# A two-layer graph kernel: the adjacency in quarters of a tile through a ring of six, where halves went through a ring of three

### What is the reference?

```python
# x: (8192, 128) float32, adj: (8192, 8192) int32, bernoulli(0.000488)
h = relu(layernorm(x))
hw = h @ W
e = leaky_relu(hw @ a[:128] + (hw @ a[128:]).T, 0.01)
x = x + elu(softmax(where(adj > 0, e, -1e12), axis=1) @ hw)

h = relu(layernorm(x))
Qn, Kn = cos_normalize(h @ Wq.T), cos_normalize(h @ Wk.T)
att = softmax(where(adj > 0, Kn @ Qn.T, -9e15), axis=1)
x = x + 0.5 * where(adj.sum(1) > 0, att @ h, h) + 0.5 * h
```

### What does the change do?

The parts of a tile become four, of 2048 columns (1 MB), and the places of the ring six, so the ring keeps its size. Loads, ScalarE's passes and TensorE's groups of matmuls go by quarters, with a semaphore step each; the matmuls themselves stay as they are, four to a quarter where there were eight to a half. Each call for one half becomes two calls for quarters at the same place in the order of each engine.

```diff
-HALF = N // 2
-RING = 3
+PARTS = 4
+HALF = N // PARTS
+RING = 6
...
-        entries = sb("entries", [P, T, 2])
+        entries = sb("entries", [P, T, PARTS])
...
             def load_half(i):
 
-                if i < 2 * T:
-                    t, h = i // 2, i % 2
+                if i < PARTS * T:
+                    t, h = i // PARTS, i % PARTS
                     after(sp, bits_ready, i - RING + 1)
                     after(sp, halves_added, i - RING + 1)
                     sp.dma_start(wide[:, i % RING], tiles(adj, t, t + 1)[:, 0, h * HALF:(h + 1) * HALF]) \
...
             for g in range(GROUPS):
                 store_h(g, g % 2)
-                if g % 2 and g // 2 < RING + 4:
-                    load_half(g // 2)
+                if g % 2 and g < RING + 8:
+                    load_half(g - 1)
+                    load_half(g)
 
             def step(s, par):
                 if s > 1:
-                    load_half(2 * s + RING)
-                    load_half(2 * s + RING + 1)
+                    for q in range(PARTS):
+                        load_half(PARTS * s + RING + q)
...
-            pool.wait_ge(bits_ready, 2 * T)
-            pool.wait_ge(halves_added, 2 * T)
+            pool.wait_ge(bits_ready, PARTS * T)
+            pool.wait_ge(halves_added, PARTS * T)
...
             def add_half(t, par, h):
 
-                i = 2 * t + h
+                i = PARTS * t + h
...
                 if g % 2:
-                    add_half(g // 4 - FREE // 4, g // 4 % 2, g // 2 % 2)
+                    for q in range(2):
+                        add_half(g // 4 - FREE // 4, g // 4 % 2, g // 2 % 2 * 2 + q)
...
                 if new:
                     add_half(s, par, 0)
+                    add_half(s, par, 1)
...
                 if new:
-                    add_half(s, par, 1)
+                    add_half(s, par, 2)
+                    add_half(s, par, 3)
...
             def spread_bits(t, par, h):
 
-                i = 2 * t + h
+                i = PARTS * t + h
                 after(pe, adj_loaded[i % RING], i // RING * 16 + 16)
                 if h == 0:
                     after(pe, searched, t - 1)
-                for k in range(BITS // 2):
-                    last = nc.tensor.matmul(words[par], planes[:, h * BITS // 2 + k],
+                for k in range(BITS // PARTS):
+                    last = nc.tensor.matmul(words[par], planes[:, h * BITS // PARTS + k],
                                             low_byte[:, i % RING, k * WORDS:(k + 1) * WORDS],
-                                            start=(h == 0 and k == 0), stop=(h == 1 and k == BITS // 2 - 1))
+                                            start=(h == 0 and k == 0),
+                                            stop=(h == PARTS - 1 and k == BITS // PARTS - 1))
                 last.then_inc(bits_ready, 1)
...
                 if new:
                     spread_bits(s, par, 0)
+                    spread_bits(s, par, 1)
...
                 if new:
-                    spread_bits(s, par, 1)
+                    spread_bits(s, par, 2)
+                    spread_bits(s, par, 3)
...
                 if lag(1):
-                    after(dve, bits_ready, 2 * s)
+                    after(dve, bits_ready, PARTS * s)
```

More of the change, by code:

```diff
@@ L1068, in _ @@
                 if g % 2:
-                    spread_bits(g // 4 - FREE // 4, g // 4 % 2, g // 2 % 2)
+                    for q in range(2):
+                        spread_bits(g // 4 - FREE // 4, g // 4 % 2, g // 2 % 2 * 2 + q)
             project(GROUPS - 1, (GROUPS - 1) % 2)
```

### Where does the old version spend its time?

One profiled execution on the slowest core, in us unless ns is written; L12 is line 12 of the kernel. 1 busy time (PEld: TensorE's weight loads), 2 busy tenths in 40 slices (PEclk: granted clock), 3 DMA queues, 4 the chain that ended last, 5 costly groups with the idle time before them and its releaser, 6 DMA issues.

```text
span 1162.0 us, 18898 instructions
## 1 busy us (share of the span) xinstructions
PE 838.2 (72%) x4112; PEld 554.9 (48%) x4112; DVE 818.0 (70%) x5660; ACT 857.0 (74%) x1569; POOL 718.6 (62%) x742
## 2 busy tenths in 40 slices
PE   4756778777777887777877877788743667777766
PEld 3533344444444544444444444444523566666665
DVE  5536677787777787777767767777743467887786
ACT  3777788888888898888888888888332357677674
POOL 3213354555454546777777777777767777777774
PEclk9988787888788878878787788787556689899997
DMA  5887999999999999999999999998112222222232
GB/s 203 311 293 289 420 413 384 392 401 379 396 397 389 397 386 388 395 376 394 383 402 388 387 378 386 393 400 338 46 45 63 63 67 71 69 71 73 69 70 53
DMA packets 54706, 325.82 MB, mean 280 GB/s; under 512 B 15065, under 2 KB 23691, under 8 KB 38228
## 3 DMA queue, kind: packets, MB, share of 16 engines
q1 hardware_dynamic: 34132, 285.69, 61.7%
q0 software_dynamic: 20480, 39.16, 12.5%
HBM read 316.08 MB, written 12.85 MB: 283 GB/s over the span
## 4 chain that ended last, share of the span: by engine, by line
DMA 36%; PE 19%; POOL 14%; issue 12%; DVE 11%; ACT 7%; POOLq 0%; SPq 0%; DVEq 0%; ACTq 0%
DMA room<-in_adj 31%; POOL room L816 12%; PE bank L1056 8%; ACT summed_half L939 5%; DMA room<-rows,edge_node 3%; PE bank L1097 3%; PE bank L1134 2%; PE bank L1142 2%; POOL G L822 1%; PE bank L1040 1%; DMA G<-rows,gather_at 1%; DVE room L1496 1%; PE bank L1093 1%; DVE top L1208 1%; ACT room L902 1%
## 5 line engine op out<-in xcount | busy, mean ns | idle before, releaser
L939 ACT ACTIVATE summed_half<-room 128x4096 uint8<-128x4096 int32 x128 | 462.7, 3615 | 83.0 <-DMA room<-in_adj 78.3
L822 POOL DMA_INDIRECT G<-rows,gather_at x320 | 325.1, 1016 | 186.7 <-issue 128.8
L816 POOL DMA_INDIRECT room<-rows,edge_node x320 | 312.5, 976 | 98.0 <-issue 91.9
L1056 PE MATMUL bank<-room,planes 128*128 128x512 fp8e5 x1024 | 333.5, 481 | 7.6 <-DMA room<-in_adj 7.5
L1056 PEld LDWEIGHTS bank<-room,planes 128*128 128x128 fp8e5 x1024 | 118.2, 116 | 195.2 <-issue 124.0
L1134 PE MATMUL bank<-H,away 128*128 (+1 forms) x640 | 98.9, 308 | 79.1 <-DVE away L1251 78.7
L921 ACT ACTIVATE away<-edge_mid,neg_mid 128x256 f32<-128x256 f32 (+1 forms) x256 | 127.8, 547 | 14.7 <-DVE neg_mid L1361 6.8
L1134 PEld LDWEIGHTS bank<-H,away 128*128 128x128 f32 x640 | 86.3, 213 | 91.1 <-issue 69.0
L1496 DVE CUSTOM_DVE_ANT_0 room<-bank,room 128x128 f32<-128x128 f32 x320 | 72.9, 287 | 75.5 <-DMA room<-rows,edge_node 65.3
L1105 PEld LDWEIGHTS bank<-G,collect 128*128 128x128 f32 x640 | 95.7, 226 | 61.4 <-DVE collect L1258 57.3
L1258 DVE TENSOR_SCALAR collect<-lane,edge_row,weight 128x128 f32<-128x128 f32 x320 | 94.4, 353 | 41.9 <-ACT weight L971 41.9
(11 more groups left out here) (154 smaller groups left out, 1382.0 us busy)
## 6 DMA issues: line engine op xcount, KB each, us to landing
room<-in_adj SPq DMA_DIRECT2D x128, 2048.0 KB, 12.9
G<-rows,gather_at POOLq DMA_INDIRECT x320, 6.7
room<-rows,edge_node POOLq DMA_INDIRECT x320, 6.1
rows<-room SPq DMA_DIRECT2D x16, 264.0 KB, 6.4
rows<-row_out SPq DMA_DIRECT2D x16, 264.0 KB, 13.7
X<-in_x SPq DMA_DIRECT2D x8, 512.0 KB, 6.8
out_rows<-hp SPq DMA_DIRECT2D x64, 64.0 KB
w0x<-in_w SPq DMA_DIRECT2D x1, 64.0 KB, 1.8
```

The costliest lines, as they stand in the source:

```text
L816: nc.gpsimd.indirect_dma_start(out=rows, out_offset=None, in_=table, in_offset=bass.IndirectOffsetOnAxis(ap=nodes, axis=0)).then_inc(lande ...
L822: nc.gpsimd.indirect_dma_start(out=G[:, par, c], out_offset=None, in_=rows0, in_offset=bass.IndirectOffsetOnAxis(ap=gather_at[:, par, c:c ...
L939: nc.scalar.activation(summed_half[:], wide[:, i % RING], ACT.Copy, accum_out=entries[:, t, h:h + 1]).then_inc(halves_added, 1)
L1056: last = nc.tensor.matmul(words[par], planes[:, h * BITS // 2 + k], low_byte[:, i % RING, k * WORDS:(k + 1) * WORDS], start=(h == 0 and k ...
```

### How long did it take before?

| | |
|---|---|
| median of 3 runs | 1164.83 us (1162.2 to 1166.87) |
| profiled execution | 1163.68 us, its span 1162.0 us |
| granted TensorE clock, mean | 0.82 |
| TensorE busy | 838.2 us (72%) |
| VectorE busy | 818.0 us (70%) |
| ScalarE busy | 857.0 us (74%) |
| GpSimd busy | 718.6 us (62%) |
| adjacency loads | 128 of 2048 KB, median 12.9 us from issue to landing |
| HBM read, written | 316.08 MB, 12.85 MB |

### Did it help?

Run time stayed within half a per cent, down by 0.38%.

| | before | after |
|---|---|---|
| median of 7 runs each | 1164.36 us | 1160.57 us (1156.93 to 1161.52) |
| ratio, 95% interval | | 0.9962 (0.9945 to 0.9978) |
| profiled execution, span | 1163.68, 1162.0 | 1160.57, 1158.8 |
| ScalarE busy | 857.0 | 886.5 |
| DMA packets | 54706 | 73143 |

The change made the kernel faster by 0.38%, that is 4.4 us of 1164.36, with 2.6 to 6.4 us inside the interval (the ratio is not that of the two medians, which differ by 3.8 us); 6 us were forecast.

A forecast was written before the change was run, and what follows sets the result against it. Adjacency transfers were taken to set the pace, with DMA engines busy 0.98 of 145 to 815 us. Terms -1.9 - 1.8 - 4 + 1.5 = -6 us gave 1159 us, 8 times in 10 between 1145 and 1172.

The forecast's parts named there:

- The DMA pause ahead of the streaming ends 1.9 us earlier: Ring refill issued at 94.72 us: a place comes free half a TensorE pass earlier, 4 x 0.48 = 1.9 us gained.
- The last work behind the last transfer shrinks by 1.8 us: End of the adjacency stream: the last tile's work behind its last transfer shrinks by half a ScalarE pass, 1.8 us.
- Some 4 us of idle DMA time are won back in the streaming: Streaming, 145 to 815 us: DMA engines idle 2%, about 13 us, of which about 4 us were taken to come back.
- Smaller packets cost nothing: Adjacency loads: smaller packets were to cost nothing, as 3.4 KB and 13 KB mean packets both ran at 25.3 GB/s per engine.
- ScalarE pays about 0.8 us more per tile, hidden in the streaming: ScalarE's added pass and sum cost some 0.4 us per half, about 0.8 per tile, hidden in 1.8 us idle each.
- About 1.5 us of this show in the normalisation ahead of the streaming: Ahead of the streaming, where four halves are worked in the normalisation, about 1.5 us of ScalarE's added time may show.
- The feared turn to a slower kernel: Streaming: ScalarE's idle time used up, 0.2 us more per tile than the transfers take, end at 1176 us; slower 0.19.

### Why was the prediction right in its direction and close in its size?

Forecast were 1159 us, 6 us less than before, between 1145 and 1172; measured were 1160.57 us, 0.38% less. The direction was right. The chances named a gain over 0.5% first, with 0.43, and the gain that came is of the next class, within 0.5%, which had 0.38.

The main cause of the 0.38% is the earlier refill of the ring. A place is refilled as soon as both TensorE and ScalarE have worked a quarter, where it had to wait for a whole half. With the changed kernel left as it is and only the refills held back until both quarters of a half had been worked, the kernel took 1.0016 (0.9995 to 1.0036) of the time before, against 0.9962 (0.9945 to 0.9978) for the change: 0.54%, or 6.3 us, hang on that wait. With the two half-widths, 0.0020 and 0.0016, added in squares, that is 0.54 +- 0.26%, or 6.3 +- 3.0 us. Both engines are needed: with ScalarE by halves the ratio was 1.0009 (0.9993 to 1.0026), with TensorE by halves 1.0003 (0.9983 to 1.0023). Starting on a quarter as soon as it lands is a minor matter: with the start held back until both quarters were there, and the release left by quarters, it was 0.9971 (0.9956 to 0.9985). This kernel and the one with the refills held back ran against the same 29 executions of the kernel before, and 0.45 +- 0.25% lies between them: what the release is worth is seen there too, without a comparison between sets of runs. How the earlier refill turns into time in the streaming is less well known than that it does; the third point below says what stays open.

Point by point:

- **The DMA pause ahead of the streaming ends 1.9 us earlier, by half a TensorE pass: right in its mechanism, less in its size.** The refill was issued at 94.72 us and is now issued at 92.68, 2.04 us earlier, but 0.57 of that comes from the stage ahead, which ended sooner. Counted from the store that ends that stage, the pause is 8.94 us where it was 10.41, 1.47 us less. The forecast took 4 x 0.48 us for the half pass; from TensorE's first matmul to the refill it was 3.34 us before and 1.90 after, 1.44 less. The pause is 10.4 to 10.7 us in all runs in which TensorE or the refill went by halves, and 8.9 in those in which both went by quarters.
- **The last work behind the last transfer shrinks by 1.8 us: right.** ScalarE's last pass takes 1.91 us where it took 3.62. It starts 0.8 us behind the last packet of its load before the change and 0.7 us behind it after; after the change it also follows the pass before it without a pause.
- **Some 4 us of idle DMA time are won back in the streaming: not shown by itself.** The forecast read a DMA share of 0.98 as 2% idle, about 13 us, and guessed that 4 of them come back. The share is no such measure: with the adjacency loaded alone it read 1.01 at 429 and at 422 GB/s. From 100 to 800 us the traces show 393 GB/s before and 396 after, and a DMA share of 0.99 and 1.01. Taking the 1.5 us of the pause from the 6.3 us that hang on the refill leaves about 5 us. But from the refill to the end of the last pass the trace shows 720.7 us before and 717.6 after, of which 1.7 us are the shorter last pass and 1.4 are left for the streaming, net of what the smaller packets cost; with the refills held back the profiled run shows 718.6, though the median of that kernel is no better than before. Single traces don't settle a term of this size, so the division between less idle time and longer packets stays open.
- **Smaller packets cost nothing: wrong.** The step compared two queues by their mean rate, 25.3 GB/s for each DMA engine: one of 3.4 KB packets (the loads of x) at the start, and that of the adjacency, of 13 KB in the mean, in the middle of the streaming. But the second was measured while other work slowed it. From 300 to 600 us the adjacency's 16 KB packets took 646 ns in the mean, 25.4 GB/s, with a median of 611; loaded alone they took 616, that is 26.6. The small packets in the same queue are under 2% of its time and hardly move its mean. So the equal rates did not say that size is free. With the adjacency loaded alone and read by no engine, halves ran at 429 GB/s and quarters at 422, 1.7% slower. In the full kernel the median packet of 16 KB took 611 ns and that of 8 KB 309, more than half, and the adjacency's packets took 667.2 us of every DMA engine before and 670.6 after, 3.4 us more (670.0 to 674.5 in the other runs with quarters). The completions went up too: packets under 512 B from 15065 to 17113, which is 128 more loads x 16. The Trainium skill, "DMA: Bandwidth & Descriptors", section "Why a DMA increments its semaphore by 16 and not by 1", says that each DMA engine that takes part ends a transfer with a write of its own to the semaphore; the trace agrees, with just these 2048. With the loads split and all passes left by half, the kernel took 1.0014 (1.0000 to 1.0028) of the time before, about 1.6 us more (0 to 3.3): this is the cost without the gain, at the edge of what the runs resolve.
- **ScalarE pays about 0.8 us more per tile, hidden in the streaming: right.** In the streaming the two passes of a half start 2.1 us apart and the second ends, with its sum read, 4.1 us behind the start of the first, where one pass and its sum took 3.71 us; twice 0.38 is 0.76 us per tile. The sum of a pass is read by an instruction of its own, 0.19 us long, in both kernels. ScalarE's busy time rose by 29.5 us, and its waiting for loads between 145 and 805 us fell from 69.5 to 38.5 us.
- **About 1.5 us of this show in the normalisation ahead of the streaming: wrong.** ScalarE was 1.53 us late there, as counted, but it ran into a wait for a store of rows, which shrank from 2.71 to 0.31 us. The stage ended 0.57 us earlier, at 83.74 us where it was 84.31; why it did is not shown. The step that failed took work on the busiest engine as delay, without looking at what the engine waits for next.

The two misses have opposite signs: 1.5 us that were counted and did not show, and some 1.6 to 3.4 us that were not counted. That they nearly cancel is luck, and the 4 us of idle time were a guess; so the sum, 6 us, is less well founded than its nearness to the measured 4.4 (2.6 to 6.4) suggests. The feared turn to a slower kernel, in which ScalarE becomes the limit, did not come: in the new kernel ScalarE still waits for loads 38.5 us in the streaming stretch.

The rate of the loads can be set beside a table as well. The Trainium skill, "DMA: Bandwidth & Descriptors", section "Measured (HBM→SBUF, 128 partitions, SWDGE, issued from GpSimd)", gives 341 GB/s for a transfer of 1 MB and 425 for one of 16 MB, issued from GpSimd. Loads of 1 MB issued by SyncE into a ring of six ran here at 422 GB/s, 98% of what those of 2 MB in a ring of three reached, and for such a stream the measurement decides. The engine that issues and the number of loads in flight both differ from the table's, and no run here separates the two.

### What carries over to other kernels?

Where a ring of fixed size feeds a stretch that is limited by transfers, cut what is released finer, not only what is loaded. Here both consumers of a place had to release it by the finer part: with either of the two by halves no gain could be measured. Weigh against it that packets of half the size cost a little more per byte (1.7% here with loads alone) and that each part costs a consumer its fixed time (0.38 us for each pass that was cut in two on ScalarE), which was hidden here while that consumer waited for the transfers anyway. Compare the prices of packets under one condition: the streaming made the mean packet of 16 KB 4.8% longer (616 to 646 ns), more than halving the packets cost per byte, and a comparison across stages hid that cost.

### What did the hardware show that was not expected?

Rows of 8 KB from HBM are not yet at the rate of rows of 16 KB: 422 against 429 GB/s with nothing else running. During the streaming of the kernel before (145 to 805 us) the median packet of 16 KB is no slower than alone, 611 against 614 ns, but the mean is, 647 against 616: 7.5% of the packets took over 1.15 times the median, where 0.4% did alone. What holds these up is not shown.

A DMA share of 1.00 or 1.01 also does not say that nothing is left to gain: with the refills held back until both quarters of a half are worked, with the passes of both engines by half, and with the whole change, the shares from 100 to 800 us lie in single traces at 1.00, 1.00 and 1.01, and the times at 1.0016, 1.0014 and 0.9962 of the time before.

A faster TensorE did not help either. With TensorE alone put back to halves the granted clock was 0.84 of full speed in the mean of 12 runs, where the kernel before had 0.82; between 100 and 800 us TensorE was busy 521 us where it had been busy 542, and the time was 1.0003 (0.9983 to 1.0023) of that before. Why the clock rose is not shown.
